# Second attention: regrouped VectorE step, key correction from a constant product on TensorE

## The edit

`sum_k`, `product0a` and `product0b` of VectorE go. TensorE multiplies the transposed keys with a constant, which gives `2k - sum of k over the head` in a part of PSUM bank 4 (`twice_less_sum`); VectorE multiplies that by k (`product0`). The routing sums move from bank 4 to bank 7. VectorE's nine groups become six, two of the newton results get their own buffers, and the stages before the heads' roots move one tile further ahead. The orders on TensorE and ScalarE change.

```diff
-NC_COLS = C_OWN + 4
+C_TWICE = C_OWN + 4
+NC_COLS = C_TWICE + 128
+             (...).astype(f), 2 * eye - same]
# GpSimd
-                        need(g, s("a1_ln1"), i, t + 7)
+                        need(g, s("a1_ln1"), i, t + 8)
# ScalarE, the order in a step: features, high, squares, copy_z, then
+                    stage(-8, copy_sums)
+                    stage(6, copy_qkv)
+                    stage(7, copy_x1)
                     stage(-4, copy_logits)
                     stage(-3, copy_x2)
-                    stage(4, root_heads)
+                    stage(5, root_heads)
                     stage(2, copy_q)
                     roots()
-                    stage(6, copy_x1)
-                    stage(5, copy_qkv)
-                    stage(-8, copy_sums)
# VectorE
-                    def product0a(i, t):
-                        v.scalar_tensor_tensor(heads_of(prods[t % 4][:, 0, :]), heads_of(qk[:, t, D:2 * D]), 2.0,
-                                               ksum[:, t % 2, :].unsqueeze(2).broadcast_to([P, H, DH]),
-                                               ALU.mult, ALU.subtract)
-                    def product0b(i, t):
-                        p0 = prods[t % 4][:, 0, :]
-                        v.tensor_tensor(p0, p0, qk[:, t, D:2 * D], ALU.mult)
+                    def product0(i, t):
+                        v.wait_ge(s("a1_twice"), BEFORE + T * i + t + 1)
+                        need(v, s("a1_qv"), i, t + 6)
+                        v.tensor_tensor(prods[t % 4][:, 0, :], banks[4][:, 3 * D:4 * D], qk[:, t, D:2 * D], ALU.mult)\
+                            .then_inc(s("a1_first"), 1)
# VectorE, a step after the change
                     stage(-1, add_attention)
                     stage(9, add_expert(0))
                     stage(4, newton_heads(0))
                     stage(3, scale_heads)
                     inverse()
                     routes(stage, 0)
                     v.drain()
                     stage(4, newton_heads(1))
                     stage(9, add_expert(1))
                     stage(3, turn)
                     newton_both(0)
                     routes(stage, 1)
                     v.drain()
                     stage(4, newton_heads(2))
                     stage(3, add_turned)
                     newton_both(1)
                     routes(stage, 2)
                     v.drain()
                     newton_both(2)
                     stage(0, product0)
                     routes(stage, 3)
                     v.drain()
                     routes(stage, 4)
                     stage(-2, normalise2)
                     stage(8, normalise1)
                     stage(2, products)
                     stage(5, sum_squares)
                     stage(9, stats1)
                     stage(-1, stats2)
                     stage(0, new_state)
                     v.drain()
                     stage(9, moments1)
                     stage(-1, moments2)
                     stage(5, inverse_heads)
                     v.drain()
# TensorE
                     stage(1, scores)
+                    stage(0, mix)
                     stage(0, add_state)
-                    stage(0, mix)
+                    stage(-8, sums)
+                    stage(1, twice_less_sum)
+                    stage(6, qkv)
                     stage(2, flip_q)
-                    stage(6, flip_x1)
+                    stage(7, flip_x1)
                     stage(-4, gates)
                     stage(-3, flip_x2)
-                    stage(-8, sums)
-                    stage(5, qkv)
                     stage(0, project)
                     stage(2, shifts)
# in add_state
+                        pe.wait_ge(s("a1_first"), BEFORE + T * i + t + 1)
+                    def twice_less_sum(i, t):
+                        wait_earlier(pe, s("a1_first"), BEFORE + T * i + t)
+                        need(pe, s("a1_qv"), i, t + 5)
+                        pe.matmul(banks[4][:, 3 * D:4 * D], keysT[:, :], K[:, C_TWICE:C_TWICE + D],
+                                  start=True, stop=True).then_inc(s("a1_twice"), 1)
```

More of the change, by code:

```diff
@@ L122, in program @@
         hstd = sb("hstd", [P, 4, 2 * H])
-        hrec = sb("hrec", [P, 3, 2 * H])
+        hrec = sb("hrec", [P, 6, 2 * H])
         recs = sb("recs", [P, 3, 2])
@@ L126, in program @@
         scaled = sb("scaled", [P, 2, 2 * D])
-        ksum = sb("ksum", [P, 2, H])
         cyclic = sb("cyclic", [P, 2, H, DH + NDIFF - 1])
@@ L184, in program @@
             s(name)
+        S["a1_twice"], S["a1_first"] = s("a0_num"), s("a0_y")
+        BEFORE = T // 2 * SEQS
         for n in range(2):
@@ L547, in store @@
                             .then_inc(s(f"a1_nat{t % 4}"), 16)
-                    stage(9, load_got)
+                    stage(10, load_got)
                     stage(-2, store)
@@ L773, in roots @@
                     def roots():
-                        if not isinstance(i, int) or 0 <= T * i + r + 8 < TOKENS // P + 9:
-                            need(a, s("a1_mv"), i, r + 9)
+                        if not isinstance(i, int) or 0 <= T * i + r + 9 < TOKENS // P + 10:
+                            need(a, s("a1_mv"), i, r + 10)
                             need(a, s("a1_var2"), i, r)
@@ L814, in copy_sums @@
                             a.wait_ge(s("a1_sums"), i + 1)
-                            copy(sums_sb[:, :], banks[4][:, 3 * D:3 * D + T * E + E]).then_inc(s("a1_scopy"), 1)
+                            copy(sums_sb[:, :], banks[7][:, 3 * D:3 * D + T * E + E]).then_inc(s("a1_scopy"), 1)
                     def features(i, t):
@@ L857, in body @@
                 stream(i, step)
-            each_body(body)
+            each_body(body, -2)
             a.wait_ge(s("a1_idx2"), SEQS)
@@ L1167, in newton @@
             def newton(work, a_, eps, scale, k):
-                r, e1, e2 = work[:, 0], work[:, 1], work[:, 2]
+                r, e1, e2 = work
                 if k == 0:
@@ L1178, in step @@
                 def step(r, stage):
-                    layernorms = not isinstance(i, int) or 0 <= T * i + r + 7 < TOKENS // P + 9
+                    layernorms = not isinstance(i, int) or 0 <= T * i + r + 8 < TOKENS // P + 10
                     def row(i, t):
@@ L1199, in moments1 @@
                     def moments1(i, t):
-                        v.bn_aggr(moments[:, t % 2, 0, :], bn1[:, t % 2, :]).then_inc(s("a1_mv"), 1)
+                        v.bn_aggr(moments[:, (t + 1) % 2, 0, :], bn1[:, t % 2, :]).then_inc(s("a1_mv"), 1)
                     def inverse():
                         if layernorms:
-                            wait_earlier(v, s("a1_std"), T * i + r + 8)
+                            wait_earlier(v, s("a1_std"), T * i + r + 9)
                             v.reciprocal(recs[:, 0, :], stds[:, (r + 1) % 2, :])
@@ L1208, in newton_both @@
                         if layernorms:
-                            newton(recs, moments[:, (r + 1) % 2, :, 1], EPS, 1, k)
+                            newton((recs[:, 0], recs[:, 1], recs[:, 2]), moments[:, (r + 1) % 2, :, 1], EPS, 1, k)
                     def normalise1(i, t):
                         need(v, s("a1_res"), i, t - T + 1)
-                        v.tensor_scalar(xn[:, t, :], row(i, t), moments[:, t % 2, 0, 0:1], recs[:, 0, 0:1],
+                        v.tensor_scalar(xn[:, t, :], row(i, t), moments[:, (t + 1) % 2, 0, 0:1], recs[:, 0, 0:1],
                                         ALU.subtract, ALU.mult).then_inc(s("a1_ln1"), 1)
@@ L1223, in inverse_heads @@
                         need(v, s("a1_hstd"), i, t + 1)
-                        v.reciprocal(hrec[:, 0, :], hstd[:, t % 4, :])
+                        v.reciprocal(hrec[:, t % 4, :], hstd[:, t % 4, :])
                     def newton_heads(k):
-                        return lambda i, t: newton(hrec, hsum[:, t % 4, :], DH * 2.0 ** -23, DH, k)
+                        return lambda i, t: newton((hrec[:, t % 4, :], hrec[:, 4, :], hrec[:, 5, :]), hsum[:, t % 4, :],
+                                                   DH * 2.0 ** -23, DH, k)
                     def scale_heads(i, t):
                         v.tensor_tensor(heads_of(qk[:, t, :]), heads_of(qk[:, t, :]),
-                                        hrec[:, 0, :].unsqueeze(2).broadcast_to([P, 2 * H, DH]), ALU.mult)
+                                        hrec[:, t % 4, :].unsqueeze(2).broadcast_to([P, 2 * H, DH]), ALU.mult)
                     def turn(i, t):
@@ L1246, in add_turned @@
                             .then_inc(s("a1_rope"), 1)
-                    def sum_k(i, t):
-                        v.tensor_reduce(ksum[:, t % 2, :], heads_of(qk[:, t, D:2 * D]), AX.X, ALU.add)
                     def products(i, t):
@@ L1294, in step @@
                     stage(-1, add_attention)
-                    stage(3, newton_heads(0))
-                    stage(8, add_expert(0))
+                    stage(9, add_expert(0))
```

(43 more changed lines are left out.)

## The program it belongs to

```python
q = _apply_rope(_rmsnorm(q, norm_w), cos, sin)      # per head of 8 numbers
k = _apply_rope(_rmsnorm(k, norm_w), cos, sin)
scores = jnp.einsum('bqhd,bkhd->bhqk', q, k)
pattern = jnp.square(scores / D_HEAD) * causal
z = jnp.einsum('bhqk,bkhd->bqhd', pattern, v).reshape(B, S, D_MODEL)
return x + z @ Wo.T * SCALE
...
x = x + _L1_attn_ref(_layernorm(x, axis=-1), ...)
```

## Baseline

| what | before |
|---|---|
| device time, median of 3 (lowest, highest) | 1472.29 us (1469.65, 1478.29) |
| the profiled execution: its time, its span | 1475.28 us, 1473.5 us |
| TensorE clock granted over the span | 0.934 of full speed |
| busy from 850 to 900 us, of 50 us | VectorE 43.58, TensorE 43.20, ScalarE 40.49, GpSimd 30.11 us |
| TensorE clock granted there | 0.97 |
| VectorE `product0a`, `product0b`, `sum_k`, mean of one | 286, 285, 269 ns |
| TensorE transpose of 128x128 float32, as L1689, mean of one | 273 ns |

### Profiler output for the unedited kernel

How to read it: one execution, slowest core, us unless ns; L and a number is a source line. 1 busy time by engine, 2 the same in 40 slices (tenths; PEclk the granted TensorE clock), 3 DMA queues, 4 the chain that set the end, 5 groups by cost and what they waited for, 6 DMA issues and landing times.

```text
span 1473.5 us, 40659 instructions
## 1 busy us (share of the span) xinstructions
PE 1245.0 (84%) x13472; PEld 1018.1 (69%) x13472; DVE 945.1 (64%) x3875; ACT 749.6 (51%) x2287; POOL 709.1 (48%) x679
## 2 busy tenths in 40 slices
PE   2787787569999938898888988888699999999997
PEld 1565565458899816665655656566489999999986
DVE  6788887534555568888888889887442222222278
ACT  1344343212222338887887878887444444444443
POOL 1034465675666613334555565564652555555400
PEclk9889787699999959999999999999799999999999
DMA  4101111355666410111111111110255777777565
GB/s 137 28 25 35 34 43 41 104 154 160 194 183 185 137 43 15 30 28 36 44 46 44 42 45 46 42 39 28 60 125 155 228 229 231 226 230 224 156 195 166
DMA packets 147654, 155.19 MB, mean 105 GB/s; under 512 B 19719, under 2 KB 120337, under 8 KB 147496
## 3 DMA queue, kind: packets, MB, share of 16 engines
q1 hardware_dynamic: 130088, 119.30, 29.8%
q0 software_dynamic: 17408, 33.87, 6.8%
HBM read 108.47 MB, written 46.70 MB: 105 GB/s over the span
## 4 chain that ended last, share of the span: by engine, by line
PE 41%; DVE 33%; DVEq 10%; issue 8%; ACT 3%; DMA 2%; SPq 2%; POOL 1%; POOLq 0%; ACTq 0%
PE bank L1452 17%; PE bank L1464 14%; DVE WT L1258 2%; PE bank L1436 2%; DVE X L1192 2%; DVE hsum L1219 2%; DVE qk L1230 2%; DVEq L1322 2%; DVE X L1159 1%; PE bank L1501 1%; DVE scaled L1241 1%; DVE xn L967 1%; DVE turned L1238 1%; DVE qk L980 1%; DVE xn L1214 1%
## 5 line engine op out<-in xcount | busy, mean ns | idle before, releaser
L628 POOL DMA_INDIRECT ys<-YT,spot x288 | 283.1, 983 | 229.9 <-DVE YT L1065 151.0
L1452 PE MATMUL bank<-XC,WT 128*128 128x256 f32 x1152 | 277.6, 385 | 2.9 <-DVE XC L1098 2.9
L648 POOL TENSOR_SCALAR_AFFINE_SELECT score<-score 128x2048 f32<-128x2048 f32 x64 | 144.9, 2263 | 225.4 <-DVE xn L1214 167.2
L1452 PEld LDWEIGHTS bank<-XC,WT 128*128 128x128 f32 x1152 | 210.9, 193 | 27.2 <-DVE XC L1098 3.8
L616 POOL DMA_INDIRECT xs<-xn,idx x128 | 123.1, 962 | 173.3 <-DVE idx L357 134.5
L694 ACT ACTIVATE HT<-bank,WT 128x256 f32<-128x256 f32 x288 | 120.7, 470 | 148.0 <-PE bank L1452 146.2
L1065 DVE TENSOR_TENSOR YT<-bank,BT 128x256 f32<-128x256 f32 x144 | 60.5, 420 | 202.9 <-PE bank L1464 202.6
L692 ACT ACTIVATE SG<-bank,WT 128x256 f32<-128x256 f32 x144 | 60.4, 471 | 177.2 <-PE bank L1452 177.2
L1464 PEld LDWEIGHTS bank<-WT,HT 128*128 128x128 f32 x1152 | 139.9, 192 | 3.7
L662 POOL DMA_INDIRECT xs<-xn,idx x128 | 125.3, 979 | 34.0 <-issue 31.8
L1464 PE MATMUL bank<-WT,HT 128*128 128x128 f32 x1152 | 140.2, 275 | 0.0
(11 more groups left out here) (241 smaller groups left out, 2665.8 us busy)
## 6 DMA issues: line engine op xcount, KB each, us to landing
WT<-w_exp SPq DMA_DIRECT2D x72, 514.5 KB, 3.3
XT<-xs SPq DMA_DIRECT2D x144, 130.0 KB, 2.4
WT<-w_exp SPq DMA_DIRECT2D x72, 258.5 KB, 2.7
got<-ys SPq DMA_DIRECT2D x64, 128.0 KB, 2.8
BT<-b_out SPq DMA_DIRECT2D x73, 64.0 KB, 3.5
ys<-YT,spot POOLq DMA_INDIRECT x288
X<-x_in SPq DMA_DIRECT2D x8, 512.0 KB, 4.2
xs<-xn,idx POOLq DMA_INDIRECT x256, 2.4
```

The costliest lines, as they stand in the source:

```text
L628: g.indirect_dma_start(ys[n], bass.IndirectOffsetOnAxis(spot[m][:, a_:a_ + 1], 0), YT[m][:, a_, :], None, bounds_check=2 * TOKENS - 1, oob ...
L648: g.affine_select(out=all_scores, in_=all_scores, compare_op=ALU.is_ge, fill=0.0, base=0, pattern=[[0, H], [1, P]], channel_multiplier=-1)\
L1452: last = pe.matmul(hp[:, c, :], own[:, P * cc:P * (cc + 1)], XC[u], start=True, stop=True)
```

## On the chip

Run time went up by 1.4%.

The changed kernel took 1496.17 us, median of 4 runs (1490.54 to 1497.78); the kernel before took 1474.48 us in the 4 runs beside it (1469.65 to 1478.29). The ratio is 1.0136, with a 95% interval of 1.0109 to 1.0162: 1.4% slower. The profiled execution took 1490.54 us, the shortest of the four, with a span of 1488.1 us against 1473.5 us: the two traces differ by 14.6 us, the medians by 21.7.

A forecast was written before the change was run, and what follows sets the result against it. The prediction took rings of waits across engines to bound the second attention's step, at about 8.25 us; 64 steps times 0.17 us made 11 us more, and it forecast 1482 us, between 1450 and 1502 us.

The forecast's parts named there:

- VectorE sets the step before, and gets lighter: Second attention: VectorE's work and drains make the old 8.08 us step; its own step would shrink some 0.7 us, to about 7.35.
- The gain turns into waits: Second attention: VectorE's gain of some 0.7 us a step is lost to waiting, and a step takes about 8.25 us.
- The ring of TensorE and ScalarE takes 8.03 us: Second attention: scores, products, projection, ScalarE's copies and roots, back to scores, sum to 8.03 us, no shorter than today's step.
- A second ring: Second attention: product0, add_state, projection, ScalarE's copies and roots, VectorE's inverse and groups two to four, about 8.25 us.
- 64 times 0.17 us, 11 us more: Second attention: each of 64 steps grows by 0.17 us, 11 us in all, the extra fill step adding hardly anything.
- The other side, 1440 us: Second attention: rings close in about 7.6 us, 64 times 0.5 gives 32 us less; faster by over 0.5% had chance 0.28.

## Review

### Why the prediction was right, and what it mis-sized

The main cause of the measured outcome, 1496.17 us against 1474.48: the new orders put TensorE's projection, and ScalarE's copies of its result, into the ring that joins one step of the second attention to the next, and that ring now takes 8.2 to 8.3 us in nearly every step, whether the step has routing work or not. A ring is a chain of waits that comes back to its first instruction one step later. With the projection and its copy moved back to their old places and all else as changed, the kernel took 1443.95 us, 0.9768 of the kernel before instead of 1.0136, and the mean step fell from 8.24 to 7.32 us.

- **VectorE sets the step before, and gets lighter.** Right. With the projection and its copy in their old places and product 0 on VectorE as before, VectorE's six groups, the stages further ahead and the smaller moves gave 0.9785 of the time before, and the mean step fell from 7.93 to 7.52 us. The prediction put VectorE's own step at about 7.35 us with the product moved, 0.7 us off a step of 8.08. No run shows that step by itself: with the product on TensorE and the long ring gone, TensorE sets the plain step, at 7.21 us.
- **The gain turns into waits.** Right, and VectorE's waits show it. From 622 to 1010 us VectorE of the changed kernel is busy 303.86 us, against 340.08 us before. Its waits there (for what: us in total, times, longest), then ScalarE's and TensorE's, are these; `hstd` are the heads' roots, `stds` those of the layernorms, and L1660 is the projection:

```profile
DVE hrec L1226 <- ACT hstd L785: 44.1, 48, 2.0
DVE recs L1207 <- ACT stds L780: 10.8, 45, 0.5
```

```profile
ACT qk L771 <- PE bank L1660: 58.0, 47, 1.7
```

```profile
PE bank L1677 <- ACT logits L771: 30.6, 48, 0.6
```

  VectorE waits 44.1 us in 48 steps for the heads' roots. These sit behind ScalarE's copies of the projection, for which ScalarE itself waits 58.0 us. Before, VectorE's wait for the heads' roots in this stretch was this:

```profile
DVE hrec L1224 <- ACT hstd L783: 1.5, 3, 0.8
```

- **The ring of TensorE and ScalarE takes 8.03 us.** Right as a mechanism, 2% short in sum: it called 8.03 us no shorter than the old step, which it had read as 8.08 and so was 0.05 longer. Scores, mix and add_state took 3.80 us (853.93 to 857.73; forecast 3.83), the product 0.33 (0.16), the projection until ScalarE starts 0.84 (0.85), ScalarE's copies of q, k, v 0.71 (0.69), three small copies 0.37 (about 0.5), roots to the end of the last key copy 1.90 (1.85), and the hand-over to the next scores 0.25 (0.15 for all hand-overs): 8.20 us. The product's 0.16 is close to the distance of two turns of the same size in the trace before (0.17 us, 854.02 to 854.19). But a turn is one record in the trace and the product two, and behind add_state it takes 0.33 us of the stream. Issued a second time in a row, it adds 0.22 us.
- **A second ring, from ScalarE's last roots through VectorE's inverse and next three groups to product 0 and add_state, sets the step at 8.25 us.** This named the wrong ring. VectorE does wait for those roots, 0.23 us in the step read and 10.8 us in all, but product 0 is ready at 857.01 us and TensorE begins add_state only at 857.24: 0.23 us to spare. The chain of waits holds no VectorE work. The forecast's step was near the measured 8.24 us by luck.
- **64 times 0.17 us, 11 us more.** This is the term that was mis-sized, and the old step is at fault. It was read as 8.08 us from one step, and that step had routing work. Over steps 9 to 56 the old step is 7.93 us, about 7.4 in plain ones. A ring takes nearly the same time in each step, so it costs most where VectorE had been quickest: some 0.8 us in plain steps, 0.31 us in the mean, 17.9 us from the first step to the last. The forecast was 1482 us (11 us on 1472.29 is 1483), the measured time 1496.17 us: the loss was 21.7 us by the medians, about twice the forecast one. The range of 1450 to 1502 us held it, but it held a gain of 1.5% as well.
- **The other side, 1440 us.** Its condition was that the rings close in about 7.6 us, so that the engines' own work sets the step. In the changed kernel they do not. With the projection and its copy back, the plain step is 7.21 us, nearly all of it TensorE's own work, and the time is 1443.95 us.

The Trainium skill, in "Perfetto Trace Analysis", section Identifying the Most-Contended Engine, says to optimize the engine with the highest occupancy first; TensorE it judges by other figures than its busy time. For the kernel before, the trace agrees as far as it goes: VectorE was busy for 340.08 of 388 us (TensorE 335.63), and the run with VectorE's six groups, without the product and the new places of the projection and its copy, was 2.2% faster. For the changed kernel it does not: VectorE's busy time fell by 36 us and the kernel became slower, no engine is busy over 86% of that stretch (TensorE 332.91 us), and moving two lines, with no work taken away, gave 3.6%. The same page, section Optimization Strategy, says to find the gaps of an engine, the semaphore it waits on there and what would make it come sooner. Here that leads to the ring: TensorE's largest wait, 30.6 us, is for ScalarE's small copies, and these stand behind the copies of the projection.

### What to carry to other kernels

Before an order is changed in a software pipeline, follow each chain that starts and ends at the same instruction one step later, across engines, and add it up in the new order: its sum is a floor for the step, however idle each engine is. Put work that only a later step needs (here the projection and its copies) behind the work that closes the ring. And take the old step's time from many steps: a new floor costs most in the short ones, which a single long step hides.

### What the runs showed of the hardware

- A product of 128x128 float32 on TensorE took between 0.22 and 0.33 us of a step, by its neighbours: 0.33 us between the state's products and the projection (857.73 to 858.06), 0.22 us when issued again right behind itself (step 8.20 to 8.42 us). Its recorded duration, two records together, was 0.49 us.
- Hand-overs were unequal. TensorE's scores began 0.25 us after the end of the key copy on ScalarE (861.88 to 862.13), while ScalarE began 0.02 us after the end of the projection. TensorE's ends are modelled in the profile, so part of the difference may lie there.
- TensorE's granted clock was 1.00 of full speed over 622 to 1010 us in the changed kernel and 0.98 before. The changed kernel had the higher of the two levels, 2.4 GHz, throughout, so the loss there does not come from the clock.
